# One kernel, its front in another order: transposes, first values, own masks, key-value products and late column loads

## The edit

The products of the front keep their shapes and results; their order changes, and the number of unread products. On TensorE five pairs of unread products come ahead of the wait for the rows and six behind it (nine behind it before); the four token transposes stand right behind the first bias columns, ahead of the unread products; the value biases follow 12 unread products; `values(0, 0)` and `values(0, 1)` move from ahead of the loop to steps -5 and -4, and `key_values(0)` from step -3 to step 0. On ScalarE two zeroings of the value tiles come ahead of the token copy, two behind the value biases, the high parts of K and Q ahead of the value weights, and the row loads move to step -6. On VectorE the own-head masks (`own_masks`) move from ahead of the loop to step -1, and the additions of the values to steps -4 and -3; `states(0)`, one step behind `key_values(0)`, moves from step -2 to step 1. Eight column loads of ScalarE's queue go to SyncE's, six of them ahead of the stacks. GpSimd writes the ones into the value tile behind all four splits.

```diff
-    KT_AT, KV_AT = -6, -3
+    KT_AT, V_AT, KV_AT = -6, (-5, -4), 0
+    OWN_AT = -1
     LATE_COLS_AT, LATE_MIX_AT, LATE_B1_AT = 1, 3, 5
...
     RESIDUAL_0_AT = 6
-    KEEP_AT = {-7: 2, -6: 2, -5: 3, -4: 3, -2: 3, -1: 3, 0: 2, 1: 2}
+    KEEP_AT = {-7: 4, -6: 3, -5: 1, -4: 1, -3: 3, -2: 3, -1: 2, 0: 2, 1: 2}
...
+            def keep_going_early(n):
+                for _ in range(n):
+                    nc.tensor.matmul(sc[1][:, 0:P], ones[:, :], ones[:, :], start=True, stop=True)
+            pe.wait_ge(fill_set, 1)
+            keep_going_early(5)
             pe.wait_ge(rows_loaded, 16 * 4)
-            pe.wait_ge(fill_set, 1)
             nc.tensor.matmul(sc[0][:, 0:1], g1_row, ones[0:1, 0:1], start=True, stop=True)
...
-            for _ in range(9):
-                nc.tensor.matmul(sc[1][:, 0:P], ones[:, :], ones[:, :], start=True, stop=True)
+            keep_going_early(6)
             pe.wait_ge(cols_ready, 2)
...
             bias_column(QA).then_inc(pre_full, 1)
-            pe.wait_ge(fill_set, 3)
-            keep_going(3)
             pe.wait_ge(ident_ready, 1)
...
             ins.then_inc(misc_full, 1)
-            keep_going(3)
+            pe.wait_ge(fill_set, 3)
+            keep_going(2)
             pe.wait_ge(w_ready, 1)
...
             project(0, KS)
+            keep_going(12)
+            value_biases()
             keep_going(8)
-            value_biases()
-            pe.wait_ge(w_ready, 2)
-            values(0, 0)
-            values(0, 1)
             pe.wait_ge(const_ready, 3)
...
                     turn_keys(0)
+                for j in range(2):
+                    if s == V_AT[j]:
+                        pe.wait_ge(w_ready, 2)
+                        values(0, j)
                 if s == KV_AT:
...
             spare(0, KS)
+            for k, row in enumerate((gm, bm, bp_a, bo_s)):
+                sp.dma_start(cols2[:, k:k + 1], row.rearrange("(p a) -> p a", a=1)).then_inc(late_loaded, 16)
+            for k in range(2):
+                sp.dma_start(b1m_c[:, k:k + 1], b1m[k * P:(k + 1) * P].rearrange("(p a) -> p a", a=1))\
+                    .then_inc(mlp_loaded, 16)
...
             load_maxima(0)
+            for k in range(2, FC):
+                sp.dma_start(b1m_c[:, k:k + 1], b1m[k * P:(k + 1) * P].rearrange("(p a) -> p a", a=1))\
+                    .then_inc(mlp_loaded, 16)
             spare(1, KA)
...
             split(0, QA)
-            ones_in_values(0)
             split(0, QS)
             split(0, KS)
+            ones_in_values(0)
             ones_in_values(1)
...
             def late_rows():
-                for k, row in enumerate((gm, bm, bp_a, bo_s)):
-                    act.dma_start(cols2[:, k:k + 1], row.rearrange("(p a) -> p a", a=1)).then_inc(late_loaded, 16)
-                for k in range(FC):
-                    act.dma_start(b1m_c[:, k:k + 1], b1m[k * P:(k + 1) * P].rearrange("(p a) -> p a", a=1))\
-                        .then_inc(mlp_loaded, 16)
                 for dst, row in ((b_out, b2m), (ffnb_b, ffn_b)):
...
                 wait_unit(act, U)
+                act.wait_ge(eps_set, 1)
                 if U >= 2:
...
             ins.then_inc(w_ready, 1)
+            act.wait_ge(fill_set, 3)
+            zero_values(0, 0)
+            zero_values(0, 1)
             turned(0)
-            act.wait_ge(fill_set, 3)
+            act.wait_ge(bias_ready, 1)
+            high_part(0, KA)
+            high_part(0, QA)
             turn_window_order(w_v[:, 0, :], w_raw[:, 0, 2 * P:3 * P], ACT.Identity, scale=cols[:, 0:1])
...
                 .then_inc(w_ready, 1)
-            act.wait_ge(bias_ready, 1)
-            high_part(0, KA)
-            zero_values(0, 0)
-            high_part(0, QA)
-            zero_values(0, 1)
             act.wait_ge(bias_ready, 2)
...
             exp_min(0, QS)
-            zero_values(0, 2)
             below_zero(0, KS)
...
             high_part(0, KS)
-            zero_values(0, 3)
             wait_misc_full(act, "v_bias")
...
             ins.then_inc(misc_free("v_bias"), 1)
-            late_rows()
-            act.wait_ge(eps_set, 1)
+            zero_values(0, 2)
+            zero_values(0, 3)
...
                     nc.scalar.activation(b_mix[:, :], m[:, 256:384], ACT.Copy).then_inc(misc_free("late_mix"), 1)
+                if s == -6:
+                    late_rows()
                 if s in (-7, -5, -4, -3):
...
+            def own_masks():
+                dve.wait_ge(ident_ready, 1)
+                nc.vector.tensor_reduce(head_of[:, :], ident[:, :].rearrange("p (c h) -> p h c", h=HG), AX_X, ALU.add)\
+                    .then_inc(head_ready, 1)
+                step(nc.vector.memset(own[:, :, :], 0.0))
+                step(nc.vector.tensor_reduce(eps_col[:, :], ident[:, E::VP], AX_X, ALU.add))
+                nc.vector.tensor_scalar(eps_col[:, :], eps_col[:, :], DEN_EPS, None, ALU.mult).then_inc(eps_set, 1)
+                dve.wait_ge(head_ready, 1)
+                for s in range(G):
+                    half = slice(s * ROWS, (s + 1) * ROWS)
+                    for r in range(2):
+                        nc.vector.tensor_copy(
+                            own[half, 8 * s + r:8 * s + 8:2, :],
+                            head_of[half, 4 * r:4 * r + 4].rearrange("p (h a) -> p h a", a=1).to_broadcast([ROWS, 4, E + 1]))\
+                            .then_inc(own_ready, 1)
...
             elu_end(0, KS)
-            dve.wait_ge(ident_ready, 1)
-            nc.vector.tensor_reduce(head_of[:, :], ident[:, :].rearrange("p (c h) -> p h c", h=HG), AX_X, ALU.add)\
-                .then_inc(head_ready, 1)
-            step(nc.vector.memset(own[:, :, :], 0.0))
-            step(nc.vector.tensor_reduce(eps_col[:, :], ident[:, E::VP], AX_X, ALU.add))
-            nc.vector.tensor_scalar(eps_col[:, :], eps_col[:, :], DEN_EPS, None, ALU.mult).then_inc(eps_set, 1)
-            dve.wait_ge(head_ready, 1)
-            for s in range(G):
-                half = slice(s * ROWS, (s + 1) * ROWS)
-                for r in range(2):
-                    nc.vector.tensor_copy(
-                        own[half, 8 * s + r:8 * s + 8:2, :],
-                        head_of[half, 4 * r:4 * r + 4].rearrange("p (h a) -> p h a", a=1).to_broadcast([ROWS, 4, E + 1]))\
-                        .then_inc(own_ready, 1)
             dve.wait_ge(const_ready, 3)
...
             phi_rest(0, KS)
-            wait_misc_drained(dve, "v_bias")
-            values(0, 0)
-            values(0, 1)
...
                     top(s + LEAD)
+                for j in range(2):
+                    if s == V_AT[j] + 1:
+                        wait_misc_drained(dve, "v_bias")
+                        values(0, j)
+                if s == OWN_AT:
+                    own_masks()
                 if s == -LEAD:
```

## What the kernel has to compute

```python
xn = layernorm(x)                       # then layernorm again with g1, b1 inside the block
# window attention: 16 heads of 8, blocks of 128, each sees itself and the block before
scores = einsum('bhnre,bhnse->bhnrs', qb, kc) / sqrt(8); band mask (s >= r+1) & (s <= r+128)
attn_out = softmax(scores) @ vc @ Wp_a + bp_a
# linear attention, chunks of 128: q, k = elu(..) + 1.0001
A = (qi @ ki.T) * tril;  num = qi @ S + A @ vi;  den = qi @ z + A.sum(-1);  S += ki.T @ vi;  z += ki.sum
ssm_out = (num / (den + 1e-6)) @ Wo_s + bo_s
x1 = xn + (attn_out + ssm_out) @ Wo + bo
out = x + x1 + gelu(layernorm(x1) @ W1 + b1m) @ W2 + b2m + fp8_fake_quant(xn) @ fp8_fake_quant(weight).T + bias
```

## Baseline

| what | value |
|---|---|
| time, median of 3 | 278.37 us (276.41 to 280.02) |
| the profiled execution | 279.05 us, span 277.2 us |
| granted TensorE clock over the span | 0.944 |
| granted clock, 20 to 25 / 25 to 30 / 30 to 35 / 35 to 50 us | 0.92 / 0.50 / 0.89 / 1.00 |
| busy: PE, DVE, ACT, POOL | 82%, 70%, 62%, 56% |
| VectorE busy, 10 to 15 / 15 to 20 / 30 to 35 / 35 to 40 us | 3.60 / 2.77 / 4.62 / 4.90 of 5 us |
| VectorE busy, 40 to 45 / 45 to 50 us | 3.52 / 2.56 of 5 us |

### One profiled run, no edit

How to read it: one execution, slowest core, us unless ns; L and a number is a source line. 1 busy time by engine, 2 the same in 40 slices (tenths; PEclk the granted TensorE clock), 3 DMA queues, 4 the chain that set the end, 5 groups by cost and what they waited for, 6 DMA issues and landing times.

```text
span 277.2 us, 8446 instructions
## 1 busy us (share of the span) xinstructions
PE 228.4 (82%) x3241; PEld 155.2 (56%) x3241; DVE 192.9 (70%) x862; ACT 171.0 (62%) x292; POOL 155.2 (56%) x203
## 2 busy tenths in 40 slices
PE   5996877898799869979987985997697675999874
PEld 5754334564476446647644753675475553668634
DVE  7758894769758364975745699677989999357230
ACT  5376358988666968776685865568445783441540
POOL 8052306778778586487868547577453684300350
PEclk9997799999989999988999998699879997999999
DMA  5646633340551062044015204300000500010111
GB/s 151 162 108 178 166 107 88 100 135 1 138 137 42 15 171 61 4 112 124 3 33 153 61 4 118 103 17 8 0 5 4 154 2 2 0 38 2 39 38 40
DMA packets 26258, 19.56 MB, mean 71 GB/s; under 512 B 4453, under 2 KB 26090, under 8 KB 26218
## 3 DMA queue, kind: packets, MB, share of 16 engines
q1 hardware_dynamic: 24770, 18.88, 24.8%
q10 hardware_dynamic: 1448, 0.14, 0.4%
HBM read 3.42 MB, written 1.05 MB: 16 GB/s over the span
## 4 chain that ended last, share of the span: by engine, by line
PE 50%; DVE 27%; ACT 14%; issue 7%; DMA 1%; ACTq 1%; DVEq 0%
DVE masked_s L1409 9%; PE sc L623 5%; PE acc L643 5%; PE acc L486 5%; ACT pe_ring L1075 5%; PE sc L465 3%; PE sc L446 3%; PE misc L359 3%; PE acc L501 3%; PE sc L428 3%; DVE stack L1521 2%; PE misc L522 2%; PE misc L385 2%; PE acc L513 2%; PE misc L544 2%
## 5 line engine op out<-in xcount | busy, mean ns | idle before, releaser
L1409 DVE CUSTOM_DVE_ANT_0 masked_s<-sc,mask_band 128x192 bf16<-128x192 f32 x192 | 56.9, 352 | 25.5 <-PE sc L428 24.8
L1075 ACT ACTIVATE pe_ring<-sc 128x1024 f32<-128x1024 f32 x56 | 57.6, 1028 | 18.8 <-PE sc L446 18.4
L927 POOL TENSOR_SCALAR_AFFINE_SELECT pe_ring<-pe_ring 128x512 f32<-128x512 f32 x48 | 31.3, 653 | 38.1 <-ACT pe_ring L1075 37.8
L935 POOL TENSOR_SCALAR_AFFINE_SELECT pl_ring<-pl_ring 128x1024 f32<-128x1024 f32 x32 | 35.2, 1099 | 12.7 <-ACT pl_ring L1082 12.5
L1082 ACT ACTIVATE pl_ring<-sc 128x1024 f32<-128x1024 f32 x32 | 32.8, 1024 | 14.4 <-PE sc L465 14.3
L486 PE MATMUL acc<-pe_ring,v 128*32 128x128 f32 x896 | 38.4, 292 | 0.0
L929 POOL TENSOR_SCALAR_AFFINE_SELECT pe_ring<-pe_ring 128x512 f32<-128x512 f32 x48 | 31.0, 646 | 0.0
L486 PEld LDWEIGHTS acc<-pe_ring,v 128*32 128x32 f32 x896 | 22.2, 113 | 7.7 <-issue 1.0
L446 PE MATMUL sc<-stack 64*128 64x128 bf16 x448 | 23.4, 227 | 3.2 <-DVE maxc L1409 3.0
L446 PEld LDWEIGHTS sc<-stack 64*128 64x128 bf16 x448 | 13.5, 97 | 17.7 <-issue 15.9
L428 PE MATMUL sc<-stack 64*64 64x192 bf16 x384 | 18.1, 266 | 4.4 <-DVE maxc L1409 2.8
(11 more groups left out here) (190 smaller groups left out, 475.7 us busy)
## 6 DMA issues: line engine op xcount, KB each, us to landing
stack<-parts SPq DMA_DIRECT2D x96, 128.0 KB, 2.5
stack<-zeros SPq DMA_DIRECT2D x11, 128.0 KB, 2.8
rest<-L_attn_x SPq DMA_DIRECT2D x4, 256.0 KB, 3.5
out<-phi_q SPq DMA_DIRECT2D x4, 256.0 KB, 2.3
xn_all<-L_attn_x SPq DMA_DIRECT2D x3, 256.0 KB, 5.1
w<-L_attn_W SPq DMA_DIRECT2D x2, 256.0 KB, 3.1
xn_all<-L_attn_x SPq DMA_DIRECT2D x4, 64.0 KB, 1.9
stack<-c_cols SPq DMA_DIRECT2D x16, 16.0 KB
```

What stands on the lines that cost most here:

```text
L927: pool.affine_select(out=prev, in_=prev, pattern=[[0, 4], [-1, C]], compare_op=ALU.is_gt, fill=0.0, base=0, channel_multiplier=1)
L935: pool.affine_select(out=p, in_=p, pattern=[[0, 8], [1, C]], compare_op=ALU.is_ge, fill=0.0, base=0, channel_multiplier=-1).then_inc(lin_m ...
L1075: nc.scalar.activation(dst, src, ACT.Exp).then_inc(sc_free(use), 1)
L1409: ins = nc.vector.tensor_tensor_reduce(out=masked_s[:, g % 2, o:o + w], in0=sc_of(use)[:, o:o + w], in1=mask, scale=1.0, scalar=2 * NEG, o ...
```

## Expected

Up to step 0 a chain through the front (token copy, projections, splits, stacks, VectorE's maxima) was taken to bind; exponentials about 4.4 us earlier, less 1.3 us given back, net 3.1 us: 275.3 us, range 272.7 to 278.0.

## Measured

Change in run time: +1.6%.

| | kernel before | changed kernel |
|---|---|---|
| median of 20 executions | 278.44 us (276.41 to 281.84) | 282.0 us (279.07 to 286.5) |
| profiled execution, its span | 279.05 us, 277.2 us | 282.22 us, 280.4 us |

The ratio is 1.0155, with an interval of 1.0126 to 1.0184: slower by 1.6%, some 4.3 us, where 3.1 us less had been forecast. The two medians differ by 3.6 us (ratio 1.0128); the ratio is of the executions without a slower state, in which 4 of the changed kernel's 20 ran.

A forecast was written before the change was run, and what follows sets the result against it.

The forecast's parts named there:

- 3.1 us less: Whole kernel: exponentials about 4.4 us earlier, 1.3 us given back, net 3.1 us, so 275.3 us.
- the first maxima's product near 23 us: TensorE's front: this product, which waited until 28.02 us before, should start near 23 us, about 5 us earlier.
- The term for the projections: TensorE's front: with transposes right behind bias columns and normalised tokens, projections, first at 13.67 us before, start about 2.5 us earlier.
- that for the stack transfers: SyncE's front: transfers for Q and K of the window begin near 13.2 us instead of 15.74 us.
- the two value additions: VectorE, between first maxima's product and first exponentials: additions come in and cost 1.4 us of the lead.
- the states: VectorE, between first maxima's product and first exponentials: they move out and save 0.65 us.
- the exponentials would begin 4.4 us earlier: First exponentials, at 40.67 us before, should begin near 36.3 us, about 4.4 us earlier.
- strongest way to the other side: SyncE's small loads delay stacks 2 us, the clock falls again, the jam in steps 0 and 1 costs 3 us: about 279.5 us.
- What is given back in steps 0 and 1: Own masks (1.4 us) delay tile 7's maxima, key-value products (1.8 us) stand on TensorE; with VectorE's slack, 1.3 us lost.
- The premise that the front's lead shifts everything behind it: Up to step 0 the front's chain binds, so what it gives up ahead of the first exponentials should shift everything behind.

## Afterwards

### Why the prediction was wrong

**What the front gained up to the first maxima was read rightly.** The prediction had the first maxima's product near 23 us, about 5 us earlier, by an earlier turn of the tokens, earlier stacks, and value products and own masks out of the way. It started at 23.6 us, 4.4 us earlier. The term for the projections (2.5 us) measured 2.2 us, that for the stack transfers (2.5 us) 1.7 us.

**The step that failed is the one from there to the first exponentials.** The prediction added 1.4 us for the two value additions, took off 0.65 us for the states, and let VectorE run without a wait, so that the exponentials would begin 4.4 us earlier, near 36.3 us. Their scores began at 41.0 us on TensorE, 0.35 us later than before. (The terms as given, 5 less 1.4 plus 0.65, make 4.25 us; that slip is small beside the miss of 4.7 us.) The sum counted the work that moved and put the waits that its new places make at nothing. The second value product takes the `misc` buffer of the first; the addition that drains it had been put one step behind the product and, within that step, behind the maxima; and the product for VectorE's next maxima stands behind the second value product on TensorE. So VectorE's maxima held back VectorE's own addition, the addition held back a product, and that product held back the next maxima's product. TensorE waited 4.1 us, VectorE then 3.1 us. That TensorE did not pass the blocked product by is in the rows: the maxima's product started at 36.64 us, behind it, though its own buffer was free at 31.56 us. The Trainium skill, "PSUM — Partial Sum Buffer", section "Engine vs sequencer instructions", states that matmuls start and complete in program order; this trace agrees.

**The wait also cost the clock.** TensorE was busy for 0.86 us between 30 and 35 us, and from 33.1 to 40.0 us it was granted 1.2 GHz instead of 2.4. The prediction named a falling clock only as part of its strongest way to the other side, beside SyncE's small loads; in this trace these ended at 13.1 us, ahead of the first stack transfer at 14.05 us, and did no harm. (In the traced execution with the first values added one step earlier the first high part was done at 12.2 us and the transfers began at 13.05 us, behind the last load: the loads have less than 1 us to spare.) The same value product took 2.05 us there and 1.10 us when 18 unread products filled the gap; those products alone, with the wait left in, brought the first exponentials 1.7 us forward and the ratio to the kernel before from 1.0155 to 1.0068. The Trainium skill, "TensorE: Matmul & The Clock Gate", section "HAM oscillation — how this bites in real kernels", warns of idle gaps between bursts of products for this reason; the three traces of the changed kernel agree, where 6.8 to 6.9 us at half clock begin late in each 4.1 us of waiting.

**The main cause of the measured 4.3 us is this wait with the half clock behind it: without them the kernel is 3 to 4 us faster.** With the first values added one step earlier, and nothing else changed, the first exponentials began at 37.1 instead of 41.5 us on ScalarE (up to 1 us of that may be the traced execution's own) and the ratio to the kernel before fell from 1.0155 to 1.0051. With TensorE's other gaps before step 1 filled as well, the clock stayed at 1.00, the exponential of step 1 began 3.1 us earlier than in the changed kernel, and the ratio was 1.0023 (0.9993 to 1.0054): 1.3% of 278 us is 3.7 us, with the two intervals 2.5 to 4.8 us; by the medians it is 3.0 us. All else of the change was still in that kernel. A second jam of the same kind was made by putting the key-value products two steps and the own masks three steps earlier: the products wait for the second values, whose addition then stands behind maxima and masks. TensorE waited 2.5 us, the clock fell, and the kernel was 1.7% slower than the one before.

**What is given back in steps 0 and 1 had the right size and half the wrong reason.** Forecast 1.3 us, measured 1.2 us (4.53 against 3.30 us between the two exponentials). The prediction put it down to own masks and key-value products alike. With the masks made in VectorE's idle time instead, the two steps still stood 4.75 us apart, and with the key-value products ahead of step 0 as well (and the first values added a step earlier) 3.00 us: it is the 1.8 us of key-value products ahead of the next scores on TensorE. That the size came out right is luck in part.

**The premise that the front's lead shifts everything behind it did not hold either.** The kernel with the wait and the gaps mended was 1.5 us ahead of the kernel before at step 1 and not ahead at the end (ratio 1.0023). So even without the jam the forecast of 3.1 us less would have missed. In the other direction, 12 unread products ahead of step 0 of the kernel before made its step 1 1.15 us later and its time 0.8 us longer (nothing to 1.7 us): a delay of that kind does not grow.

**What stays open.** At step 1 the changed kernel was 1.6 us behind in the trace, at the end 3.6 us by the medians and 4.3 us by the ratio. So 2 to 3 us are lost behind step 1 in it, and 2 us in the kernel with the wait and the gaps mended. It is not so in every kernel with the new front: with the gap filled and the wait left in, step 1 came 1.7 us and the end 1.9 us later than in the kernel before, though step 1 is of one execution and the end of ten. Steps 1 to 8 took 22.4 us in all eleven traces. The differences that arise later arise where the granted clock is at half, in stretches that lie elsewhere in each execution: step 8 to 9 took 5.07 us in the trace of the kernel before and 6.97 us in that of the changed kernel, and steps 10 to 20 took 33.5 us in the six traces with full clock there and 34.6 us or more in the five with a stretch of half clock. Whether those stretches cost kernels with the new front more, and why, was not settled.

### What to carry to other kernels

When work is moved, follow its buffer and not only its duration: who drains it, behind what that drain stands on its own engine, and what stands behind the next use of the buffer on the engine that fills it. A loop through two in-order engines (maxima, addition, value product, next maxima's product) is not in a sum of busy times: here it held TensorE for 4.1 us, and moving the addition by one step was worth 1.0%. Time gained on one engine can open a gap on TensorE, so look at the clock in that gap before counting the gain.

### What the runs showed of the hardware that had not been expected

- In the kernel before, the clock was at half from 24.2 to 31.1 us too, around an idle stretch of TensorE of 2.15 us. It began only 0.3 us after TensorE had gone idle, at 23.9 us. In an execution of the same front in which the clock fell at 27.1 us instead, the second value product took 1.18 instead of 2.07 us and the first maxima's product started 0.8 us earlier. In the changed kernel the half clock behind the wait cost 1.7 us at the first exponentials.
- Filling a gap with unread products cost little: with 16 more of them the first exponentials began 1.1 us later than without (38.23 against 37.09 us), but 0.85 us of it stood before any of the added products could count.
- The own masks took 1.4 us on VectorE in the kernel before and 2.3 us in step -1 of the changed kernel (41.73 to 44.03 us). The difference is one copy, 0.17 us before and 1.07 us here, which ended at 43.73 us, 0.03 us behind GpSimd's first masking of exponentials (42.56 to 43.70 us). In all six traces with the masks in step -1 one copy took 0.52 to 1.07 us and ended 0.03 to 0.04 us behind that work of GpSimd; in the other five, where GpSimd was not masking, none took over 0.18 us.
- The same kernel differed between executions by over 7 us (279.07 to 286.5 us), while its first exponentials and those of step 1 began within 0.6 us in three traces.
